# Late norms moved into the first layer slots, and a reordered last drain, in a one-core attention and FFN kernel

## The chip, the cores and the metric

The kernel runs on one core of one Trainium2 chip. The metric is the device time of one execution in microseconds (us), median of several runs. The core has TensorE (PE, its weight loads are listed apart as PEld), VectorE (DVE), ScalarE (ACT), GpSimd (POOL) and SyncE (SP), which here issues most of the DMAs. Each engine works through its own instruction list in order and waits on semaphores for the others.

## The reference, cut to what matters

The input x has 4 batches of 512 tokens of width 128. First comes one attention block with 16 heads, then six layers of local attention and FFN:

```python
x = x + attention(layernorm(x), ...)          # ends in its own layernorm: layernorm(out @ Wo, g, b)
y = layernorm(x)
for i in range(6):
    y = local_attention(shift_tokens(y), ...) + y        # 16 heads, windows of 32 tokens
    y = ffn(shift_tokens(y), ...) + y                    # (a * gelu(gate)) @ W2, after a layernorm
return x + y
```

`shift_tokens` takes the second half of the channels from the token before. The FFN's inner width is 341, in three chunks of 128, 128 and 85.

## The kernel before

Everything stays on the chip; x and y are two SBUF tensors of 16 tiles (4 batches, 4 tiles of 128 tokens). `stage_a` computes the first attention, `stage_b` the six layers, and a last small block adds x and y. Each is a block of its own, and all engines meet between blocks.

**Stage A.** A loop over g handles one pair of heads of one batch in each step. Nine steps after a batch's first pair, `project_out` (PE, L718) multiplies the four tiles by Wo, `copy_out` (ACT, L788) copies each to `att`, and `out_norm(b, r)` (DVE, L898) does the two norms of the batch in pieces r = 1 to 11, one piece in each step: statistics of `att` (r 1 to 4), the product with the norm's gain (5), the inverse deviation by Newton steps (6, the helper at L177), the sum into x (7), and the same again for y = layernorm(x) (8 to 11). The pieces of batches 0 to 2 lie beside later steps. Those of batch 3 come when there is no later step: the loop runs on to `LAST` = 45 for them.

**Stage B.** A batch of a layer is number i, from 0 to 23 (i = 4 * layer + batch), and a tile is (i, t). `pipeline` (L1051) runs the slots (i, t), i to 26. In one slot different tiles are at different steps:

- (i, t) itself: `project` (four matrices of 512 columns, L1072), `square`, `rotate`, `add`, sums of squares, `seeds` (DVE, L1413), then `newton` (POOL, L1550) and `normalize_k` (POOL, L1571)
- one slot later: `turn_qk` (PE, L1085) and `copy_qk` (ACT); two slots later: `mask_scores`, `scores` (PE), `row_max` (DVE, L1449, ending in the small instruction L1458), `exponentials` (ACT, L1300); three: `row_sums` (DVE), `normalize_p` (POOL, L1578), `turn_p` (DVE), `mix` (PE, L1126); four: `copy_z` (ACT, L1293), `attend` (PE, L1142), `add_attention` (DVE, L1477), which adds to y and counts up `resid`
- the FFN of batch i: three transfers `shift_y` (SP, L1613) once all four tiles have been added, `moments` and `newton` in slot (i+2, 0), `layernorm` (ACT, L1317) in (i+2, 1), `turn_xn`, `copy_xn` and `expand` chunk 0 in (i+2, 2), chunk 1 in (i+2, 3), chunk 2 in (i+3, 0), `contract` (PE, L1201) and `add_ffn` (DVE, L1492) in (i+3, 1). After each `expand` come `gelu` (ACT, L1310) and `gate` (DVE, L1483).

PSUM has eight banks: PJ and TR (banks 0 to 3, of which `mix` also takes all four as Z), SC (4, 5) and OB (6, 7). `attend`, `expand` and `contract` share OB: `attend` writes OB[0], `expand` writes both, `contract` and `turn_xn` write OB[1]. So in a slot with an FFN chunk, `attend` waits for that chunk's gelu:

```python
if f:
    pe.wait_ge(ge_ev, 3 * f[0] + f[1] + 1)
```

The gelu and the exponentials need different function tables of ScalarE; `load_table` (L1349) loads gelu's ahead of each gelu and exp's behind it, by a one-element activation.

Slots with i = 24 to 26 have no new tile: they finish the last tiles and FFNs 21, 22 and 23. There `attend` of batch 23 runs in slots (24, 0) to (24, 3), in this order with the FFN chunks of batches 21 and 22; FFN 23 needs all four tiles of batch 23.

Of the kernel before, what the change touches and what calls it, by code (L numbers as in the profile page):

```python
# [1 line left out]

# [12 lines left out]
P = 128  # L15
# [60 lines left out]
def build(nc, a, out):  # L76

    ctx = ExitStack()
    with ctx:
# [14 lines left out]
        tab = keep("tab", [P, 2 * TSZ])  # L94
        tab_base = keep("tab_base", [P, NT, 4, DH])
        ins = dict(a)
        with ExitStack() as front:
            stage_a(nc, front, banks, ins, bias_rows, x, ident, identb, masks, y, W, WF, tab, tab_base)
        with ExitStack() as back:
            stage_b(nc, back, banks, ins, out, x, ident, identb, masks, y, W, WF, tab, tab_base)  # L100
# [27 lines left out]
ATTN_DMAS = 2 + 2  # L128

# [59 lines left out]
SEED_STEPS = 3  # L189
POOL_NEWTON = 4  # L190
# [4 lines left out]
def stage_a(nc, ctx, banks, a, bias_rows, x, ident, identb, masks, y, W, WF, tab, tab_base):  # L195
# [32 lines left out]
    og = sb("og", [P, P])  # L228
    ob = sb("ob", [P, P])
    stats = sb("stats", [P, TILES, 6])  # L230
    mv = sb("mv", [P, TILES, 2])
    rs = sb("rs", [P, TILES])
    rt = sb("rt", [P, 3, TILES])
# [40 lines left out]
    with nc.Block() as block:  # L274
# [291 lines left out]
    att = sb("att", [P, NT, P])  # L566
# [11 lines left out]
    s_sub, p_exp, n_exp, p_norm, small, tail, w_read, shifted, x_ob, b_sum = (sem("a_" + n) for n in (  # L578
        "scores_biased", "p_exp", "null_exp", "p_normed", "row_sums", "tail", "wo_copied", "null_shifted",
        "ob_added", "residual_added"))  # L580
# [10 lines left out]
    LAST = PAIRS * (NB - 1) + WO_AT + 12  # L591
# [41 lines left out]
    with nc.Block() as block:  # L633
# [197 lines left out]
        def _(dve):  # L831
# [53 lines left out]
            def moments(lo):  # L885

                for t in range(lo, lo + NT):
                    last = dve.bn_aggr(mv[:, t, :], stats[:, t, :])
                step(last)
                step(dve.tensor_scalar(rt[:, 2, lo:lo + NT], mv[:, lo:lo + NT, 1], EPS, None, ALU.add))  # L890

            def inverse_deviation(lo, first, end):

                cols = slice(lo, lo + NT)
                for make in rsqrt_steps(dve, rt[:, 2, cols], rs[:, cols], rt[:, 0, cols], rt[:, 1, cols])[first:end]:
                    step(make())

            def out_norm(b, r):  # L898

                xb = x[:, b * NT:(b + 1) * NT, :]  # L900
                if 1 <= r <= NT:
                    dve.wait_ge(w_read, NT * b + r)
                    step(dve.bn_stats(stats[:, r - 1, :], att[:, r - 1, :]))
                if r == 4:
                    moments(0)
                if r == 5:
                    for t in range(NT):
                        last = dve.scalar_tensor_tensor(att[:, t, :], att[:, t, :], mv[:, t, 0:1], og[:, :],
                                                        ALU.subtract, ALU.mult)
                    step(last)  # L910
                    inverse_deviation(0, 0, 2)
                if r == 6:
                    inverse_deviation(0, 2, RSQRT_STEPS)
                if r == 7:
                    dve.wait_ge(x_ob, b + 1)
                    for t in range(NT):
                        last = dve.scalar_tensor_tensor(xb[:, t, :], att[:, t, :], rs[:, t:t + 1], xb[:, t, :],
                                                        ALU.mult, ALU.add)
                    last.then_inc(b_sum, 1)
                if r == 8:  # L920
                    dve.wait_ge(b_sum, b + 1)
                    for t in range(NT):
                        last = dve.bn_stats(stats[:, NT + t, :], xb[:, t, :])
                    step(last)
                if r == 9:
                    moments(NT)
                    inverse_deviation(NT, 0, 2)
                if r == 10:
                    inverse_deviation(NT, 2, RSQRT_STEPS)
                if r == 11:  # L930
                    for t in range(NT):
                        c = b * NTOK + t * P
                        last = dve.tensor_scalar(y[:, c:c + P], xb[:, t, :], mv[:, NT + t, 0:1],
                                                 rs[:, NT + t:NT + t + 1], ALU.subtract, ALU.mult)
                    step(last)

            for g in range(LAST):
                if g < G:
                    biased(g)
                    null_shift(g)  # L940
                if 1 <= g < G + 1:
                    copy_turned(g - 1, 1)
                for b in range(NB):
                    out_norm(b, g - WO_AT - PAIRS * b)
                if g < G:
                    sums(g)
                if 1 <= g < G + 1:
                    copy_turned(g - 1, 3)
                    copy_turned(g - 1, 4)


def stage_b(nc, ctx, banks, a, out, x, ident, identb, masks, y, W, WF, tab, tab_base):
# [53 lines left out]
    xs_ld, wa_ld, wf_ld = (sem(n) for n in ("xs_loaded", "attn_weights", "ffn_weights"))  # L1006
# [15 lines left out]
    def y_cols(i, off, n, rows=slice(0, P)):  # L1022
        base = (i % NB) * NTOK + off
        return y[rows, base:base + n]

# [17 lines left out]
    def expand_after(k):  # L1043
        return 2 if k == 0 else 1

# [11 lines left out]
    with nc.Block() as block:  # L1057
        @block.tensor
        def _(pe):
# [82 lines left out]
            def attend(i, t, f, fold):  # L1142
# [6 lines left out]
                if f:  # L1149
                    pe.wait_ge(ge_ev, 3 * f[0] + f[1] + 1)  # L1150
# [36 lines left out]
            def expand(i, k, g):  # L1187
# [8 lines left out]
                for s, bank in ((1, OB[0]), (0, OB[1])):  # L1196
# [18 lines left out]
            def slot(i, t):  # L1215
                g = NT * i + t
                f, fold = ffn_at(i, t), fold_at(i, t)
                for j in range(4):
# [7 lines left out]
                    if t == 2 and j == 0 and live(i - 2):  # L1226
# [3 lines left out]
                    if t == 1 and j == 1 and live(i - 3):  # L1230
                        contract(i - 3, g)
                    if f and j == expand_after(f[1]):
                        expand(*f, g)
# [4 lines left out]
                if live(i, t, 4):  # L1238
                    attend(*lagged(i, t, 4), f, fold)
                if f:  # L1240
                    pe.wait_ge(gtd, 3 * f[0] + f[1] + 1)
                if t == 1:
                    wait(pe, yd, i - 2)
                if live(i):
                    wait(pe, xw_ev, g)
# [3 lines left out]
                if live(i, t, 3):  # L1249
                    mix(*lagged(i, t, 3))  # L1250

# [3 lines left out]
        def _(act):  # L1255
# [54 lines left out]
            def gelu(i, k):  # L1310
# [3 lines left out]
                act.activation(gel[0:n, k % 2, :], OB[0][0:n, :], ACT.Gelu,  # L1314
# [34 lines left out]
            def load_table(n, kind):  # L1349


                wait(act, tables_in, 2 * n + kind)
# [5 lines left out]
            def slot(i, t):  # L1358
                f, fold = ffn_at(i, t), fold_at(i, t)
                if live(i, t, 4):  # L1360
                    copy_z(*lagged(i, t, 4))
                for j in range(4):
# [4 lines left out]
                    if t == 2 and j == 0 and live(i - 2):  # L1367
# [5 lines left out]
                    if t == 1 and j == 1 and live(i - 2):  # L1373
                        layernorm(i - 2)
                    if f and j == expand_after(f[1]):
                        load_table(3 * f[0] + f[1], 0)
# [299 lines left out]
```

## Time and profile before

Three runs: 2158.58 us median (2149.32, 2158.58, 2159.91). The profiled execution took 2152.22 us; its span is 2150.4 us and its mean granted TensorE clock 0.984.

| engine | busy us | share of the span |
|---|---|---|
| PE | 1909.9 | 89% |
| PEld | 1273.0 | 59% |
| ACT | 1712.7 | 80% |
| DVE | 1640.3 | 76% |
| POOL | 1359.6 | 63% |

Stage A ends at about 407 us, the layers' last new tile is in work at 2058 us, and the last transfer lands close to the end. In the timeline's rows the columns are start (us), duration (us), engine, line, operation, out<-in, shapes and count, and in brackets how long the engine had been idle and what released it. In the windows' rows they are the stretch, its length, busy us (and instructions) of PE, PEld, DVE, ACT and POOL, the granted TensorE clock (1.00 is 2.4 GHz, 0.50 is 1.2 GHz), the DMA engines' busy share and GB/s.

### The profile page before, as it was taken

How to read it: one execution, taken by the hardware profiler on the slowest of the kernel's cores; microseconds unless marked ns; L12 is line 12 of the kernel's file. 1: busy time of each engine (PE TensorE's matmuls, PEld its weight loads, DVE VectorE, ACT ScalarE, POOL GpSimd, SP SyncE). 2: the span in 40 equal slices, each digit the busy share in tenths (PEclk: the TensorE clock that was granted, in tenths of full speed). 3: DMA queues.
4: the chain of work that ended last, by engine and by line, in shares of the span. 5: the costliest groups of instructions: out<-in, count | busy, mean ns of one | idle time of the engine just before them, and what ended most of it. 6: DMA issues, size and time to landing. Idle time of an engine off the chain costs nothing. (4 is left out here: it accounts for less than half of the span.)

```text
span 2150.4 us, 61371 instructions
## 1 busy us (share of the span) xinstructions
PE 1909.9 (89%) x23634; PEld 1273.0 (59%) x23634; DVE 1640.3 (76%) x3047; ACT 1712.7 (80%) x4261; POOL 1359.6 (63%) x2268
## 2 busy tenths in 40 slices
PE   5899998678999999999999999999999999999984
PEld 4455655445666566656666566656666666666662
DVE  4567777578887888787888888888778788888851
ACT  3676676267888888888888988888889888898874
POOL 0555555367776666767667766676666776676640
PEclk9999999889999999999999999999999999999997
DMA  4100000100001000010000010000100000000000
GB/s 129 67 1 1 1 1 1 41 2 6 3 17 48 7 2 7 17 47 5 4 7 17 9 41 7 7 17 2 48 7 7 5 14 7 7 7 2 7 7 25
DMA packets 53050, 35.21 MB, mean 16 GB/s; under 512 B 35716, under 2 KB 48392, under 8 KB 51992
## 3 DMA queue, kind: packets, MB, share of 16 engines
q1 hardware_dynamic: 50152, 29.00, 4.7%
q8 instruction: 191, 3.13, 0.5%
q10 hardware_dynamic: 2608, 2.26, 0.3%
q14 instruction: 99, 0.81, 0.1%
HBM read 23.88 MB, written 1.09 MB: 12 GB/s over the span
## 5 line engine op out<-in xcount | busy, mean ns | idle before, releaser
L1400 DVE TENSOR_TENSOR b_rot<-bank,tab 128x1024 f32<-128x1024 f32 x384 | 465.7, 1219 | 290.6 <-ACT b_sq L1278 288.8
L1547 POOL TENSOR_TENSOR b_qk<-b_rot 128x512 f32<-128x512 f32 x384 | 477.9, 1277 | 9.2 <-DVE b_rot L1400 9.2
L1306 ACT ACTIVATE b_pr<-bank,b_nb,b_rn 128x64 f32<-128x64 f32 x1536 | 461.0, 405 | 5.9 <-DVE b_nb L1458 5.3
L1082 PE MATMUL bank<-W,b_xT 128*128 128x512 f32 x768 | 406.0, 611 | 10.1 <-DVE b_rot L1400 2.2
L1154 PE MATMUL bank<-b_vo,b_zT 128*128 128x128 f32 x3072 | 366.3, 278 | 52.7 <-ACT b_gel L1314 35.1
L1154 PEld LDWEIGHTS bank<-b_vo,b_zT 128*128 128x128 f32 x3072 | 351.9, 192 | 72.2 <-issue 72.2
L1560 POOL TENSOR_TENSOR b_nt<-b_rn 128x32 f32<-128x32 f32 (+2 forms) x294 | 70.8, 241 | 442.7 <-DVE b_rn L1430 427.3
L1278 ACT ACTIVATE b_sq<-bank 128x512 f32<-128x512 f32 x384 | 232.3, 605 | 72.7 <-PE bank L1082 67.9
L1095 PEld LDWEIGHTS bank<-ident,b_qk 128*128 128x128 f32 x1536 | 185.1, 141 | 170.3 <-issue 136.3
L643 POOL TENSOR_TENSOR pr<-pr,rinv 128x128 f32<-128x128 f32 (+3 forms) x256 | 175.1, 721 | 141.3 <-DVE rinv L866 141.3
L1095 PE MATMUL bank<-ident,b_qk 128*128 128x128 f32 x1536 | 235.3, 276 | 8.8 <-POOL b_qk L1576 8.4
L1138 PE MATMUL bank<-b_pT,b_xw 32*128 32x512 f32 x1536 | 194.2, 619 | 44.0 <-DVE b_pT L1474 43.9
L1409 DVE TENSOR_REDUCE b_ssq<-b_sq 128x16 f32<-128x1024 f32 x192 | 220.7, 1187 | 0.0
L1297 ACT ACTIVATE b_zT<-bank 128x512 f32<-128x512 f32 x384 | 198.0, 607 | 17.7 <-PE bank L1138 17.3
L1576 POOL TENSOR_TENSOR b_qk<-b_qk,b_rn 128x512 f32<-128x512 f32 x192 | 196.4, 1044 | 5.8
L798 ACT ACTIVATE pr<-pr,negm 128x256 f32<-128x256 f32 (+3 forms) x256 | 140.2, 550 | 67.2 <-DVE negm L842 67.2
L1120 PEld LDWEIGHTS bank<-b_kT,b_qT 64*32 64x32 f32 x12288 | 134.8, 106 | 98.7 <-issue 98.6
L1581 POOL TENSOR_TENSOR b_pr<-b_pr,b_rinv 128x1024 f32<-128x1024 f32 x96 | 182.7, 1903 | 6.5 <-DVE b_rinv L1467 6.5
L1353 ACT ACT_TABLE_LOAD x144 | 184.8, 1283 | 2.6
L1120 PE MATMUL bank<-b_kT,b_qT 64*32 64x64 f32 x12288 | 167.4, 225 | 2.7 <-issue 2.5
L842 DVE CUSTOM_DVE_ANT_0 pr<-bank,bias,nsn 128x256 f32<-128x256 f32 (+3 forms) x256 | 125.6, 547 | 56.7 <-PE bank L679 56.7
L1458 DVE SCALAR_TENSOR_TENSOR b_nb<-b_mx,b_rn 128x8 f32<-128x8 f32 x192 | 159.8, 832 | 6.6
(175 smaller groups left out, 3054.9 us busy)
## 6 DMA issues: line engine op xcount, KB each, us to landing
W<-in_L_ffn_Wqkv SPq DMA_DIRECT2D x6, 1536.0 KB, 6.8
bias<-bias_rows SPq DMA_DIRECT2D x4, 1024.0 KB, 9.5
W<-in_L_ffn_Wo SPq DMA_DIRECT2D x6, 512.0 KB, 7.0
b_xs<-y SPq DMA_DIRECT2D x24, 128.0 KB
b_xs<-y SPq DMA_DIRECT2D x24, 127.0 KB
out<-x SPq DMA_DIRECT2D x4, 256.0 KB, 2.6
WF<-in_L_ffn_W SPq DMA_DIRECT2D x3, 341.0 KB
b_WF_odd<-in_L_ffn_W SPq DMA_DIRECT2D x3, 341.0 KB
```

The lines of the kernel that those rows point to most:

```text
L1082: pe.matmul(PJ[j % 2][:, :], xT[:, WIN + t * P:WIN + (t + 1) * P], cols(W, i, WSZ, O_QKV + 512 * j, 512), start=True, stop=True).then_inc( ...
L1095: last = pe.transpose(TR[j % 2][:, q * P:(q + 1) * P], qk[:, t % 2, j, q * P:(q + 1) * P], ident[:, :])
L1120: last = pe.matmul(SC[e][rows, q * 2 * WIN:(q + 1) * 2 * WIN], qT[half, t % 2, q, rows], kT[half, q, at:at + 2 * WIN], start=False, stop=True,
L1138: last = pe.matmul(Z[w][:, :].rearrange("p (h n) -> p h n", h=HEADS), xw[rows, t, back, :], pT[rows, :, 1 - back, :], start=back == 0, sto ...
L1154: last = pe.matmul(OB[0][:, 0:P], zT[:, h, :], vo[:, (i // NB) % 2, h, :], start=h == 0, stop=h == HEADS - 1)
L1278: act.activation(sq[:, j, :], PJ[j % 2][:, :], ACT.Square).then_inc(sq_ev, 1)
L1297: act.activation(zT[:, :, WIN * w:WIN * w + WIN], Z[w][:, :].rearrange("p (h n) -> p h n", h=HEADS), ACT.Copy).then_inc(z_ev, 1)
L1306: last = act.activation(pr[:, t % 2, q, e, :], SC[e][:, 2 * WIN * q:2 * WIN * (q + 1)], ACT.Exp, bias=nb[:, e, q:q + 1], scale=rn[:, t, h: ...
L1400: dve.tensor_tensor(rot2[:, j, :, :].rearrange("p k (h d) -> p k h d", d=DH), PJ[j % 2][:, :].rearrange("p (h d) -> p h d", d=DH).unsqueez ...
L1409: dve.tensor_reduce(ssq[:, t % 2, HEADS * part:HEADS * (part + 1)], sq[:, 2 * part:2 * part + 2, :].rearrange("p j (h d) -> p (j h) d", d=DH),
L1547: pool.tensor_tensor(halves(qk[:, t % 2, j, :]), halves(rot2[:, j, 0, :]), halves(rot2[:, j, 1, :])[:, :, ::-1, :], ALU.add).then_inc(adde ...
L1576: pool.tensor_tensor(half, half, scale, ALU.mult).then_inc(normd, 1)
```

## The change

- The pieces r = 4 to 11 of batch 3's two norms go from stage A's last steps into the first eight slots of stage B, on DVE between `row_sums` and the first `rotate`. Stage A's loop ends eight steps earlier. POOL's `copy_y` of batch 3 waits for them in slot (2, 3).
- `shift_y` issues its transfers tile by tile, as each tile has been added: eleven small ones in place of three.
- In slots with i of 24 and more, PE does `attend` and `mix` first and then `turn_xn`, `expand` and `contract`; ACT does its gelus, `layernorm` and `copy_xn` last, gelu of chunk 2 one slot later, behind `layernorm`, and without `load_table`; DVE does `gate` and `add_ffn` last, that of chunk 2 one slot later.
- The FFN of batch 23 takes a pair of banks of its own for each chunk (OB, PJ, TR), without the wait for the gate of the chunk before.
- The last block is gone. POOL adds y to x for batches 20 to 23 (`sum_x`), `add_ffn` of these adds to x, and SP stores each batch when its `add_ffn` is done.

```diff
+NORM_LATE, NORM_PIECES = 4, 12
-    LAST = PAIRS * (NB - 1) + WO_AT + 12
+    LAST = PAIRS * (NB - 1) + WO_AT + NT
...
                 for b in range(NB):
-                    out_norm(b, g - WO_AT - PAIRS * b)
+                    r = g - WO_AT - PAIRS * b
+                    if b < NB - 1 or r < NORM_LATE:
+                        out_norm(b, r)
...
+    def ffn_banks(i, k):
+        pair = (OB, PJ, TR)[k] if i == BATCHES - 1 else OB
+        return pair[1], pair[0]
...
-            def attend(i, t, f, fold):
+            def attend(i, t, f, fold, ending):
                 if f:
-                    pe.wait_ge(ge_ev, 3 * f[0] + f[1] + 1)
+                    pe.wait_ge(ge_ev, 3 * f[0] + f[1] + (0 if ending else 1))
+                if ending and t == 1:
+                    pe.wait_ge(ge_ev, 3 * (i - 2) + 3)
...
-            def expand(i, k, g):
+            def expand(i, k, g, ending):
-                wait(pe, resid, done(g - 4))
-                wait(pe, gtd, 3 * i + k)
+                wait(pe, resid, done(g - 3 if ending else g - 4))
+                if i < BATCHES - 1 or k == 0:
+                    wait(pe, gtd, 3 * i + k)
...
             def slot(i, t):                                    # PE
+                ending = i >= BATCHES
-                    if t == 2 and j == 0 and live(i - 2):
+                    if t == 2 and j == 0 and live(i - 2) and not ending:
                         turn_xn(i - 2, g)
...
                 if live(i, t, 3):
                     mix(*lagged(i, t, 3))
+                if ending and t == 2 and live(i - 2):
+                    wait(pe, yd, i - 2)
+                    turn_xn(i - 2, g)
+                if ending and f:
+                    expand(*f, g, True)
+                if ending and t == 1 and live(i - 3):
+                    contract(i - 3, g)
...
+                if ending:                                     # ACT, at the end of the slot
+                    if t == 1 and live(i - 2):
+                        layernorm(i - 2)
+                    if t == 2 and live(i - 2):
+                        copy_xn(i - 2)
+                    if t == 1 and live(i - 3):
+                        gelu(i - 3, 2)
+                    if t >= 2 and f:
+                        gelu(*f)
...
+                if i >= BATCHES - NB:                          # DVE, add_ffn
+                    dve.wait_ge(summed, i - (BATCHES - NB) + 1)
+                    rows = x_cols(i)
...
                 if live(i, t, 3):                              # DVE, slot
                     row_sums(*lagged(i, t, 3))
+                late = NORM_LATE + NT * i + t
+                if late < NORM_PIECES:
+                    out_norm(NB - 1, late)
...
+                if ending:                                     # DVE, at the end of the slot
+                    if t == 1 and live(i - 3):
+                        gate(i - 3, 2)
+                        add_ffn(i - 3)
+                    if t >= 2 and f:
+                        gate(*f)
...
+            def sum_x(i):                                      # POOL, end of slot (i + 2, 1)
+                pool.wait_ge(resid, NT * i + NT)
+                pool.tensor_tensor(x_cols(i), x_cols(i), y_cols(i, 0, NTOK), ALU.add).then_inc(summed, 1)
...
-                wait(sp, resid, NT * i + NT)
                 wait(sp, xnd, i)
-                sp.dma_start(xs[:, :, 0:DH], rows(slice(0, P))[:, :, 0:DH]).then_inc(xs_ld, 16)
-                sp.dma_start(xs[1:P, :, DH:P], rows(slice(0, P - 1))[:, :, DH:P]).then_inc(xs_ld, 16)
-                sp.dma_start(xs[0:1, 1:NT, DH:P], ...).then_inc(xs_ld, 16)
+                for t in range(NT):
+                    wait(sp, resid, NT * i + t + 1)
+                    rows = y_cols(i, t * P, P)
+                    sp.dma_start(xs[:, t, 0:DH], rows[:, 0:DH]).then_inc(xs_ld, 16)
+                    sp.dma_start(xs[1:P, t, DH:P], rows[0:P - 1, DH:P]).then_inc(xs_ld, 16)
+                    if t + 1 < NT:
+                        sp.dma_start(xs[0:1, t + 1, DH:P], rows[P - 1:P, DH:P]).then_inc(xs_ld, 16)
```

## Rows read from the trace of the kernel before

**Rows 1.** Timeline, the end of stage A and the first layer product.

```profile
396.24 0.28 ACT L791 ACTIVATE att<-bank 128x128 f32<-128x128 f32 x1 [2.12 <-PE bank L727]
...
405.79 1.11 DVE L933 TENSOR_SCALAR y<-x,mv,rs 128x128 f32<-128x128 f32 x4
...
409.09 0.45 PE L1065 MATMUL bank<-ident,b_yc 128*128 128x128 f32 x1 [12.89 <-POOL b_yc L1540]
```

**Rows 2.** Timeline, slot (0, 3): the first rotate.

```profile
455.65 1.23 DVE L1400 TENSOR_TENSOR b_rot<-bank,tab 128x1024 f32<-128x1024 f32 x1 [2.84 <-ACT b_sq L1278]
```

**Rows 3.** Line L1458, 192 instructions: duration in ns, least, median, most.

```profile
L1458 DVE SCALAR_TENSOR_TENSOR b_nb<-b_mx,b_rn x192: 166/806/1915, 439.5 to 2078.4; 128x8 f32<-128x8 f32 x192
```

**Rows 4.** Timeline, one of newton's instructions, and a long one beside L1458.

```profile
451.48 0.24 POOL L1560 TENSOR_TENSOR b_nt<-b_rn 128x32 f32<-128x32 f32 x1 [3.01 <-DVE b_rn L1430]
...
2075.83 1.90 POOL L1581 TENSOR_TENSOR b_pr<-b_pr,b_rinv 128x1024 f32<-128x1024 f32 x1
...
2076.18 1.57 DVE L1458 SCALAR_TENSOR_TENSOR b_nb<-b_mx,b_rn 128x8 f32<-128x8 f32 x1
```

**Rows 5.** The page, part 5: POOL's sum of 512 columns.

```profile
L1547 POOL TENSOR_TENSOR b_qk<-b_rot 128x512 f32<-128x512 f32 x384 | 477.9, 1277 | 9.2 <-DVE b_rot L1400 9.2
```

**Rows 6.** Timeline of the drain, slots (24, 0) to (24, 2).

```profile
2061.31 1.88 PE L1198 MATMUL bank<-b_hT,b_WF_odd 128*85 128x512 f32 x4
...
2062.13 1.28 ACT L1353 ACT_TABLE_LOAD   x1
...
2066.41 5.32 PE L1154 MATMUL bank<-b_vo,b_zT 128*128 128x128 f32 x32 [0.35 <-ACT b_gel L1314]
...
2071.66 2.00 PE L1138 MATMUL bank<-b_pT,b_xw 32*128 32x512 f32 x16
...
2073.93 1.48 PE L1120 MATMUL bank<-b_kT,b_qT 64*32 64x64 f32 x128
...
2075.45 0.69 DVE L1453 TENSOR_REDUCE b_mx<-bank 128x8 f32<-128x512 f32 x1 [0.99 <-PE bank L1120]
...
2075.91 1.65 ACT L1322 ACTIVATE b_xn<-b_xs,b_nmean,b_rn 128x128 f32<-128x128 f32 x4
...
2077.78 4.84 ACT L1306 ACTIVATE b_pr<-bank,b_nb,b_rn 128x64 f32<-128x64 f32 x16 [0.22 <-DVE b_nb L1458]
...
2078.12 3.74 PE L1154 MATMUL bank<-b_vo,b_zT 128*128 128x128 f32 x32
...
2079.07 1.23 DVE L1474 STREAM_TRANSPOSE b_pT<-b_pr 128x1024 f32<-128x1024 f32 x1
...
2082.66 1.22 DVE L1463 TENSOR_REDUCE b_rsum<-b_pr 128x16 f32<-128x1024 f32 x1 [0.47 <-ACT b_pr L1306]
...
2083.86 2.06 ACT L1297 ACTIVATE b_zT<-bank 128x512 f32<-128x512 f32 x4 [1.23 <-PE bank L1138]
```

**Rows 7.** Windows: the granted clock while PE has nothing to do.

```profile
2115.00:2120.00 5.00, 0.00 (x0) 0.00 (x0) 2.60 (x14) 0.00 (x0) 1.39 (x7) 0.50 0.01 1
```

**Rows 8.** Timeline from the last attention tile to the end.

```profile
2105.12 0.29 DVE L1481 TENSOR_TENSOR y<-bank,y 128x128 f32<-128x128 f32 x1 [3.21 <-PE bank L1154]
...
2115.86 0.87 DVE L1438 BATCH_NORM_STATS2 b_stats<-b_xs 128x6 f32<-128x128 f32 x4 [6.78 <-DMA b_xs<-y]
...
2125.49 3.78 PE L1198 MATMUL bank<-b_hT,b_WF_odd 128*128 128x512 f32 x4 [0.93 <-ACT b_hT L1331]
...
2138.98 0.75 DVE L1489 SCALAR_TENSOR_TENSOR b_gT<-bank,b_WF_odd,b_gel 85x512 f32<-85x512 f32 x1 [2.85 <-ACT b_gel L1314]
...
2139.82 2.92 PE L1208 MATMUL bank<-b_WF_odd,b_gT 128*128 128x128 f32 x24 [1.63 <-DVE b_gT L1489]
...
2142.78 0.69 DVE L1495 TENSOR_TENSOR y<-bank,y 128x512 f32<-128x512 f32 x1 [3.05 <-PE bank L1208]
2144.24 2.50 DVE L1652 TENSOR_TENSOR x<-x,y 128x512 f32<-128x512 f32 x4 [0.77 <-PEq L1057]
```

**Rows 9.** Windows: the DMA engines while the shifted copy of batch 23 is under way.

```profile
2112.00:2113.00 1.00, 0.10 (x1) 0.00 (x0) 0.00 (x0) 0.00 (x0) 0.00 (x0) 1.00 0.08 18
```

More of the change, by code:

```diff
@@ L1 @@
 from contextlib import ExitStack
+from itertools import count
 import numpy as np
@@ L94, in build @@
         tab = keep("tab", [P, 2 * TSZ])
+        att = keep("att", [P, NT, P])
+        og = keep("og", [P, P])
+        stats = keep("stats", [P, TILES, 6])
+        mv = keep("mv", [P, TILES, 2])
+        rs = keep("rs", [P, TILES])
+        rt = keep("rt", [P, 3, TILES])
+        w_read, x_ob, b_sum = (ctx.enter_context(nc.semaphore("a_" + n)) for n in (
+            "wo_copied", "ob_added", "residual_added"))
+        norm = (x, y, att, og, stats, mv, rs, rt, w_read, x_ob, b_sum)
         tab_base = keep("tab_base", [P, NT, 4, DH])
@@ L97, in build @@
         with ExitStack() as front:
[L98 removed]
+            stage_a(nc, front, banks, ins, bias_rows, x, ident, identb, masks, y, W, WF, tab, tab_base, norm)
         with ExitStack() as back:
[L100 removed]
+            stage_b(nc, back, banks, ins, out, x, ident, identb, masks, y, W, WF, tab, tab_base, norm)
 def wait(eng, sem, value):
@@ L197, in sb, with stage_a @@
+def stage_a(nc, ctx, banks, a, bias_rows, x, ident, identb, masks, y, W, WF, tab, tab_base, norm):
+    _, _, att, og, stats, mv, rs, rt, w_read, x_ob, b_sum = norm
     def sb(name, shape, dt=F32):
@@ L883, in _ @@
             step = Chain(dve, tail)
[L885 to L896, printed above, removed]
@@ L949, in _, with stage_b @@
                     copy_turned(g - 1, 4)
-def stage_b(nc, ctx, banks, a, out, x, ident, identb, masks, y, W, WF, tab, tab_base):
+def stage_b(nc, ctx, banks, a, out, x, ident, identb, masks, y, W, WF, tab, tab_base, norm):
     def sb(name, shape, dt=F32):
@@ L1229, in slot @@
                         turn_qk(*lagged(i, t, 1), j)
-                    if t == 1 and j == 1 and live(i - 3):
+                    if t == 1 and j == 1 and live(i - 3) and not ending:
                         contract(i - 3, g)
-                    if f and j == expand_after(f[1]):
-                        expand(*f, g)
+                    if f and j == expand_after(f[1]) and not ending:
+                        expand(*f, g, False)
                     if fold and j == 1:
@@ L1366, in slot @@
                         square(i, t, j)
-                    if t == 2 and j == 0 and live(i - 2):
+                    if t == 2 and j == 0 and live(i - 2) and not ending:
                         copy_xn(i - 2)
@@ L1515, in slot @@
                     row_max(*lagged(i, t, 2), 1)
-                if f:
+                ending = i >= BATCHES
+                if f and not ending:
                     gate(*f)
-                if t == 1 and live(i - 3):
+                if t == 1 and live(i - 3) and not ending:
                     add_ffn(i - 3)
@@ L1603, in slot @@
                         normalize_k(i, t, j)
+                if t == 1 and live(i - 2) and i - 2 >= BATCHES - NB:
+                    sum_x(i - 2)
                 layer = i // NB + 1
```

171 lines of the change are left out of this document (91 added, 80 removed).

## The prediction

> **What bounds the kernel now.** I read the page first, then the timeline at both ends of stage B, then windows there. On the page all four compute engines are busy for most of the span, and nothing in the long middle is touched but the last layer's POOL work and the size of SP's transfers; so the time must come from the ends. At the first end ACT's last copy of stage A ends at 396.24 + 0.28 = 396.52, DVE works on alone until 405.79 + 1.11 = 406.90, and the first layer product starts at 409.09 [rows 1]: 10.4 us in which one engine does a serial norm. At the other end the last tile's attention is added at 2105.12 + 0.29 = 2105.41; then FFN 23 runs as one chain to the last sum at 2144.24 + 2.50 = 2146.74 [rows 8], and the span ends at 2150.4. The reader is to see in that chain a wait for a transfer (6.78 idle before the statistics at 2115.86), and matrix products at half clock: the expand at 2125.49 takes 3.78, the like one at 2061.31 1.88 [rows 6, 8]. Before it PE stood idle and the granted clock was 0.50, the lower level [rows 7].
>
> **First end.** Stage A's blocks now end with ACT's copy at 396.5 instead of DVE's 406.9: **-10.4**. What comes back is what the eight pieces cost where they now stand. They are the same instructions, 10.4 us of DVE over eight slots, 1 to 2 us each. Their cover is DVE's wait ahead of the first rotate, 2.84 us in slot (0, 3) [rows 2]. If that cover holds and POOL is not held up, the cost is 0; if no piece were covered, 10.4. There is one thing to weigh. The small instruction L1458, two inputs from SBUF, takes 0.17 us at best but 0.81 in the median [rows 3], and at 2076.18 it ends at 2077.75, just as POOL's instruction ends, 2075.83 + 1.90 = 2077.73 [rows 4]. So it waits out POOL. Of the pieces, two times nine Newton steps and eight larger products have two inputs from SBUF, and they stand right behind the seeds, where POOL runs its own Newton steps of 0.24 [rows 4]. Each of the 26 can wait for a part of 0.24, and POOL's steps, which the next turn of q and k needs, can wait for 0.16 to 0.3 of DVE's. If every one of the 26 held the chain for 0.24 it would be 6.2 us; if DVE's gaps take all of it, 0. I take **+3** (0 to 8), nearer to 0, since half of the pieces stand behind a 1.2 us row sum [rows 6] and so meet only the later part of POOL's steps.
>
> The Trainium skill ("SBUF — State Buffer", section "SBUF: two separate sides") says that VectorE, with two SBUF inputs, and GpSimd take a shared port pair as an exclusive lock for a whole instruction, and the loser blocks. By that rule, which speaks against moving norms beside POOL's work, the upper value of 6.2 would hold; the pair of rows at 2076 agrees with the rule, and no row shows how a chain of small steps fares.
>
> **Middle.** POOL gets `sum_x` twice in live slots, (22, 1) and (23, 1), each 512 columns: 1.28 by its like instruction [rows 5], behind `normalize_k`, ahead of the next slot's copy and `normalize_p`. POOL has idle time before its Newton steps, 3.01 in the row [rows 4], so 0 to 2.6; I take **+1**. The eleven transfers of `shift_y` in place of three hide in live slots: there is a slot between the last addition and the statistics. No new wait lies in a live slot but `copy_y` of batch 3, four slots behind.
>
> **Drain, attention.** Slot (24, 0): `attend` of (23, 0) no longer waits for gelu, 0.35 earlier [rows 6]; but the expand of FFN 21 (1.88) now stands behind it and `mix`, ahead of the scores of (23, 3). These end at 2073.93 + 1.48 = 2075.4 before, so at 2075.4 - 0.35 + 1.9 = 2077.0. Then row maximum 0.69, L1458 0.17 (POOL idle there), exponentials 4.84 [rows 3, 6]: 2082.8. And here a wait grows: `attend` of (23, 1) must wait for gelu (21, 2), which ACT now does last in the slot, behind these exponentials, the layernorm of 22 (1.65) and a table load (1.28) [rows 6]. With gelu at 0.7, `attend` starts at 2086.5 instead of 2078.12: 8.4 late, PE idle for 9.5 of it. After such idling the clock is low [rows 7]; `attend` takes 3.74 at the high level and 7.5 at the low one; 5.32 is the row in which the clock changes [rows 6]. I take 5.7: 2092.2. Next `mix` 2.00 and `contract` 2.92: 2097.1, `attend` (23, 2) 3.74: 2100.9. On DVE the row sums of (23, 3) stand behind gate and add_ffn of 21, which ends at 2097.1 + 0.8; 1.22 and a reciprocal, POOL's 1.90, turn_p 1.23, and `mix` (23, 3) starts at 2102.8 [rows 4, 6, 8]. It ends at 2104.8; turn_xn and copy_xn of 22 take 1.5 (an estimate, 0.7 each like gate's 512 columns); expand 1.88 to 3.78, say 2.8; gelu 0.7; `copy_z` 2.06, which ACT does only after gelu; `attend` (23, 3) 3.74 to 7.5, say 4.6; addition 0.29 [rows 6, 8]. Sum: 2116.8. Attention first would be **11.4 us later**, not earlier.
>
> **Drain, FFN 23.** From the addition to the statistics it took 10.45 [rows 8]. In that wait the DMA engines moved 18 GB/s at a share of 0.08, about one engine of sixteen [rows 9]; the shifted copy of 127 rows is 130 kB, which is 7.2 us at that rate. A quarter of it is 1.8, so 10.45 - 5.4 = 5.0; less, as the two other copies shrink too: I take 4.5 (3.8; 10.45 if the time is a fixed one per transfer). Statistics at 2121.3. From there to the first expand it was 2125.49 - 2115.86 = 9.63 [rows 8]. Into this comes what was done in the wait before: ACT does gelu (22, 2) only behind the layernorm of 23, and then gate 0.75, `contract` 2.92, add_ffn 0.69 must end ahead of `turn_xn` [rows 8], with gelu 0.7 and hand-overs 5.3; `contract` follows some 8 us of idle PE, at low clock in part, +1.9. First expand at 2138.1. Three expands on three pairs of banks at 1.88, back to back: 2143.8 (at low clock up to 5.7 more); gelu and gate 1.4, `contract` 2.92, add_ffn 0.69: 2148.9. No last block: no 0.77 and 2.50 of sums [rows 8]. From the last sum to the end of the span it took 3.7 for four batches; for one I take 3.2 (2.5 to 3.7). End at 2152.1 instead of 2150.4: **+1.7**. With the clock high throughout (1.9 less at the first attend, 0.9 and 0.9 after, 1.9 at contract) it is -3.9; with low clock in the three expands as well, +7.4.
>
> The Trainium skill ("DMA: Bandwidth & Descriptors", section "Why a DMA increments its semaphore by 16 and not by 1") has it that a copy of 127 partitions runs on one engine, by the largest divisor up to 16. Shares of 0.08 agree; by the rule the smaller copies still use one engine, so the quarter holds, and the other end, 10.45, falls away.
>
> **Sum.** -10.4 + 3 + 1 + 1.7 = -4.7 us against the profiled execution's 2152.2 (1.8 more than its span): 2147.5. That one lies 6.4 under the median of the three runs, which spread over 10.6; over the four executions the mean is 2155.0. I put the sum on that: **2150**.
>
> **Rivals.**
> 1. The drain gains too. For it: the expand, gate and table hand-overs of FFN 23 and the last block go, and if exponentials end early or the clock stays high the drain is -4 or better and the norms are free: -10.4 + 0 + 0 - 3.9 = -14.3, 2141 on the same base. Against: the wait for gelu (21, 2) is in the order of ACT's instructions, whatever the clock. Chance 0.22.
> 2. Slower: the low clock in the whole drain. Place: from `attend` (23, 1) on. If PE's pauses never let the clock rise, two more attends (+3.8 and +2.9), two mixes (+2 each), `contract` of 21 (+2.9), expand (+1), three expands (+5.7) and the last contract (+2.9) are added, 23 in all, less what lies beside DVE's path, some 4: -4.7 + 19 = +14, 2169. Against it: `attend` at 2078.12 ran at the high level, 3.74, a few us after one of 5.32 [rows 6]. It decides against the kernel from 5 us upward, all else as in the sum. With less of it but dearer norms the end is the same. Chance 0.10.
> 3. The late norms are not hidden: each piece adds its length to its slot, the cover being smaller than it looks, or POOL's port. Then +10.4 for 3: +2.7, 2158. Chance 0.10.
>
> **How the numbers follow.** Forecast 0.58, rivals 0.22, 0.10, 0.10. A difference under 0.5% (10.8 us) can't be told from no change here. The forecast and rival 3 lie within it, with some of the forecast's lower edge (0.06) going to faster; rival 1 is faster, rival 2 slower, each with a little given to the middle: faster 0.26, same 0.65, slower 0.09. Range: 2139 (rival 1 and 2 us) to 2161 (rival 3, and the median as base).
>
> **What would show it.** In the changed kernel's timeline: the first layer product about 10.4 earlier; the pieces' two-input steps longer than 0.16 beside POOL's Newton steps; at `attend` (23, 1) a pause of PE of some 9 us, released by ACT's gelu; the last attention tile added some 22 us behind it or more; statistics of batch 23 4 to 5 us after the last addition; `contract` of 22 behind the layernorm of 23; three expands without pauses. Wrong would be: `attend` (23, 1) at about 2078 less the shift, or first slots longer by more than 5 us.

## The result, and the profile after

The changed kernel takes **2145.09 us** median (2142.36 to 2148.83) against 2155.35 (2149.32 to 2160.96) of the kernel before in the same comparison, ten runs each: ratio 0.9951, 95% interval 0.9939 to 0.9962, 10.3 us less. That is 0.49%, just inside the 0.5% below which the prediction saw no change. The profiled execution took 2143.58 with a span of 2141.4, 9.0 less than the 2150.4 before.

The first end, in the timeline of the changed kernel (columns as in the rows of before):

```profile
395.88 0.28 ACT L856 ACTIVATE att<-bank 128x128 f32<-128x128 f32 x1 [2.12 <-PE bank L792]
...
398.11 0.30 PE L1093 MATMUL bank<-ident,b_yc 128*128 128x128 f32 x1 [2.27 <-POOL b_yc L1611]
```

They answer to [rows 1]: ACT's last copy is where it was, and the first layer product starts 2.2 us behind the start of that copy, not 12.9.

A late piece in a slot, VectorE's steps (L193 to L195) beside GpSimd's own Newton steps; and line L194 over the whole trace, 24 of its 30 in stage A and 6 in the late pieces (least, median, most in ns):

```profile
423.49 0.16 DVE L193 TENSOR_TENSOR rt<-rs 128x4 f32<-128x4 f32 x1
423.66 0.24 POOL L1631 TENSOR_TENSOR b_nt<-b_rn 128x32 f32<-128x32 f32 x1 [1.63 <-DVE b_rn L1486]
423.68 0.24 DVE L194 SCALAR_TENSOR_TENSOR rt<-rt 128x4 f32<-128x4 f32 x1
423.95 0.16 DVE L195 SCALAR_TENSOR_TENSOR rs<-rt,rs 128x4 f32<-128x4 f32 x1
423.98 0.26 POOL L1633 TENSOR_TENSOR b_nt<-b_nt,b_ssq 128x32 f32<-128x32 f32 x1
424.15 0.16 DVE L193 TENSOR_TENSOR rt<-rs 128x4 f32<-128x4 f32 x1
```

```profile
L194 DVE SCALAR_TENSOR_TENSOR rt<-rt x30: 161/162/236, 11.4 to 490.8; 128x4 f32<-128x4 f32 x30
```

The step at 423.68 starts just behind a GpSimd step and ends with it, 0.24 in place of 0.16; the next takes 0.16 again. So does the one at 424.15, though it starts 0.09 before the GpSimd step of 423.98 ends.

The drain, in the timeline of the changed kernel from the last exponentials on. Slot (24, 0) begins with the mask product at 2046.07 (2058.56 before); times behind that point are what can be compared:

```profile
2064.95 4.84 ACT L1346 ACTIVATE b_pr<-bank,b_nb,b_rn 128x64 f32<-128x64 f32 x16 [2.46 <-DVE b_nb L1514]
...
2069.60 1.72 ACT L1362 ACTIVATE b_xn<-b_xs,b_nmean,b_rn 128x128 f32<-128x128 f32 x4
2071.34 1.28 ACT L1354 ACT_TABLE_LOAD   x1
2072.63 0.68 ACT L1354 ACTIVATE b_gel<-bank,b_WF_odd 85x512 f32<-85x512 f32 x1
...
2073.46 6.68 PE L1184 MATMUL bank<-b_vo,b_zT 128*128 128x128 f32 x32 [9.47 <-ACT b_gel L1354]
...
2098.73 5.46 PE L1184 MATMUL bank<-b_vo,b_zT 128*128 128x128 f32 x32 [2.73 <-ACT b_zT L1337]
...
2104.23 0.29 DVE L1537 TENSOR_TENSOR y<-bank,y 128x128 f32<-128x128 f32 x1 [6.72 <-PE bank L1184]
...
2108.49 0.87 DVE L1494 BATCH_NORM_STATS2 b_stats<-b_xs 128x6 f32<-128x128 f32 x4 [0.25 <-DMA b_xs<-y]
...
2114.35 1.65 ACT L1362 ACTIVATE b_xn<-b_xs,b_nmean,b_rn 128x128 f32<-128x128 f32 x4 [6.90 <-POOL b_nmean L1640]
...
2115.91 0.67 ACT L1354 ACTIVATE b_gel<-bank,b_WF_odd 85x512 f32<-85x512 f32 x1
...
2117.41 5.49 PE L1240 MATMUL bank<-b_WF_odd,b_gT 128*128 128x128 f32 x24 [7.10 <-DVE b_gT L1545]
...
2122.94 0.69 DVE L1554 TENSOR_TENSOR x<-bank,x 128x512 f32<-128x512 f32 x1 [5.58 <-PE bank L1240]
...
2125.73 7.86 PE L1230 MATMUL bank<-b_hT,b_WF_odd 128*128 128x512 f32 x12 [0.93 <-ACT b_hT L1371]
...
2138.13 0.69 DVE L1554 TENSOR_TENSOR x<-bank,x 128x512 f32<-128x512 f32 x1 [3.04 <-PE bank L1240]
```

Two chains are to be read here. On ACT: exponentials, layernorm, table load and gelu follow without a gap, and only then does `attend` (23, 1) start, after 9.47 us of idle PE. Then at 2114.35: layernorm of 23, gelu (22, 2), and `contract` of 22 after 7.10 us of idle PE. Windows of the same trace at those places (columns as before, the clock is the third figure from the end):

```profile
2074.00:2080.00 6.00, 6.00 (x32) 5.95 (x30) 0.00 (x0) 0.00 (x0) 0.00 (x0) 0.54 0.03 6
...
2117.00:2123.00 6.00, 5.49 (x24) 5.20 (x24) 0.42 (x2) 0.00 (x0) 0.00 (x0) 0.50 0.00 0
2126.00:2134.00 8.00, 7.59 (x12) 2.72 (x12) 1.50 (x2) 1.75 (x3) 0.00 (x0) 0.71 0.00 0
```

Both products that follow these pauses run at or near the lower level, and the three expands are at it for part of their time.

Four marks in each trace split the span. Front is the start of the first layer product; middle runs from there to the first mask product of slot (24, 0); drain from there to the end of the span. The third column is the first product to the key normalization of slot (3, 0), which holds all eight pieces.

| kernel | front | to slot (3, 0) | middle | drain | span |
|---|---|---|---|---|---|
| before | 409.09 | 211.99 | 1649.47 | 91.84 | 2150.4 |
| after | 398.11 | 207.10 | 1647.96 | 95.33 | 2141.4 |
| e1_front | 396.85 | 210.09 | 1652.32 | 90.73 | 2139.9 |
| e2_drain | 407.20 | 211.69 | 1654.93 | 94.77 | 2156.9 |
| e8_before_warm | 407.00 | 210.31 | 1653.16 | 91.04 | 2151.2 |
| e9_no_pieces | 396.23 | 210.40 | 1652.90 | 92.47 | 2141.6 |
| e3_gelu21 | 398.20 | 207.86 | 1650.09 | 82.61 | 2130.9 |
| e4_gelu22 | 395.88 | 210.03 | 1652.83 | 86.29 | 2135.0 |
| e6_three | 396.54 | 210.17 | 1652.70 | 102.76 | 2152.0 |
| e7_warm_drain | 398.53 | 206.76 | 1648.32 | 88.45 | 2135.3 |
| e5_both | 395.10 | 209.00 | 1651.76 | 73.44 | 2120.3 |
| e10_attn_first | 395.44 | 210.31 | 1650.92 | 68.34 | 2114.7 |

The runs after the first two rows are the experiments below; e3_gelu21, e4_gelu22, e6_three, e7_warm_drain, e8_before_warm and e9_no_pieces are one execution each. The middle differs by 4.9 us between traces of the same code there (1647.96 in the changed kernel, 1652.83 in e4_gelu22, whose edit lies in the drain) and by 7.0 over all twelve, so one profile's middle can't price an edit of 1 us.

### The profile page after: what moved, and what is told of

Read it like the earlier page. It is cut to its first block, busy times and chain, and to the rows that moved or that the text cites. A ratio compares the mean times of both kernels' runs of the same rounds, so it can differ in the third digit from the quotient of the medians.

```text
span 2141.4 us, 61525 instructions
## 1 busy us (share of the span) xinstructions
PE 1910.3 (89%) x23634; PEld 1278.1 (60%) x23634; DVE 1628.8 (76%) x3043; ACT 1692.8 (79%) x4234; POOL 1365.0 (64%) x2272
## 4 chain that ended last, share of the span: by engine, by line
PE 47%; ACT 16%; issue 9%; DVE 7%; POOL 1%; DMA 0%; DVEq 0%; SPq 0%; ACTq 0%; POOLq 0%
PE bank L1110 12%; PE bank L1148 7%; ACT b_pr L1346 6%; PE bank L1166 6%; PE bank L1230 6%; PE bank L1184 5%; PE bank L1123 5%; ACT b_sq L1318 3%; PE bank L1240 3%; DVE b_pT L1530 2%; ACT b_gel L1354 2%; PE bank L1137 2%; ACT L1395 2%; DVE b_mx L1509 2%; ACT b_kT L1331 1%
## 5 line engine op out<-in xcount | busy, mean ns | idle before, releaser
L1331 ACT ACTIVATE b_qT<-bank 128x512 f32<-128x512 f32 x192 | 114.0, 594 | 59.4 <-PE bank L1123 59.4
```

## The experiments

**The two halves apart.** e1_front is the changed kernel with the old drain, the three transfers and the last block; only the late norms are kept. e2_drain keeps the new drain alone:

```diff
 # e2_drain, against the changed kernel
-    LAST = PAIRS * (NB - 1) + WO_AT + NT
+    LAST = PAIRS * (NB - 1) + WO_AT + 12
...
-                    if b < NB - 1 or r < NORM_LATE:
-                        out_norm(b, r)
+                    out_norm(b, r)
...
-                late = NORM_LATE + NT * i + t
-                if late < NORM_PIECES:
-                    out_norm(NB - 1, late)
...
-                if (i, t) == (NB - 1, 0):
-                    pool.wait_ge(late_norm, LATE_NORM_STEPS)
```

> The late norms in the first slots alone, with the drain, the three transfers and the last block as in the kernel before. My theory: the first end gives the whole gain and more, since the changed kernel's slots ran 12.5 us ahead at slot (24, 0): the time falls by 12 to 13 us, the drain takes 91.8 us from the first mask product of slot (24, 0) to the end, as before. Rival, the sum on record (front and middle -6.4, drain +1.7): a fall of 7 us or less.

> The drain of the change alone (order, three pairs of banks, transfers tile by tile, no last block), with the norms of batch 3 at the end of stage A as before. My theory: the drain takes 95.3 us instead of 91.8, so the time rises by 3 to 4 us. Rival, that the drain gains and something in the first end loses: a fall of 2 us or more.

Measured: e1_front 2141.93 (2135.56 to 2143.16), ratio 0.9922 (0.9900 to 0.9944); e2_drain 2158.04 (2155.64 to 2160.94), ratio 1.0009 (0.9998 to 1.0020). The late norms bring the whole gain, and the new drain gives some back. The time of e2_drain does not show that by itself, as its interval holds 1; the marks do: the three traces with the new drain have 92.47 to 95.33, the three with the old one 90.73 to 91.84. The medians differ from the same comparison's 2155.56 by -13.6 (12 to 13 was expected) and +2.5 (3 to 4), together -11.1, near the -10.3 of both. No interplay of the halves shows, though it would have to be large to show: the interval of e1_front alone runs from -21.6 to -12.1 us.

**The pieces themselves.** e9_no_pieces leaves pieces 5 to 10 of the last batch's norms out (two of the eight remain), so its time is that of less work. e8_before_warm is the kernel before with 84 products on PE that nothing reads, behind stage A's last one, to see whether the first slots are shorter only because PE has no long pause ahead of them:

```diff
 # e9_no_pieces, against the changed kernel
-                if late < NORM_PIECES:
+                if late in (NORM_LATE, NORM_PIECES - 1):
...
-                    pool.wait_ge(late_norm, LATE_NORM_STEPS)
+                    pool.wait_ge(late_norm, 4)
 # e8_before_warm, against the kernel before
+            pe.wait_ge(s_sub, 8 * G)
+            for _ in range(84):
+                pe.transpose(banks[0][:, 0:P], ident[:, :], ident[:, :])
```

> The changed kernel with only the first and the last of the eight pieces in stage B: pieces 5 to 10 of the last batch's norms are left out, so y of batch 3 is not the reference's. Theory: the pieces are covered, and slot (3, 0) comes within 1 us of where it is in the changed kernel (553.6). Rival, the term of the prediction: each delays its slot, 3 us in all, and slot (3, 0) comes 2 to 4 us earlier.

> The kernel before, with 84 transposes of the identity on PE behind stage A's last product (some 10 us that PE would stand idle), into a bank that nobody reads. Theory: the 1 to 3 us by which the changed kernel's first slots are faster beyond the 10.4 come from a clock that did not fall in the shorter pause; then here the first product starts at 409.1 as before, but slot (3, 0) is 1 to 3 us earlier against the kernel before. Rival: they come from elsewhere in the change, and the marks stay within 0.5 us of those of the kernel before.

Measured: without six of the pieces the kernel takes 2143.35, and slot (3, 0) comes 210.40 behind the first product. The eight traces of the third column that have all eight pieces lie between 206.76 and 210.31. So the pieces cost nothing that shows. (The 553.6 of the expectation is the key normalization of slot (2, 1) in the changed kernel, 553.55 from the span's start. This run has 553.75 there, and at slot (3, 0) 606.63 for 605.21: later, not earlier.) Where their time goes can be seen at two rotates, first without the pieces, in e9_no_pieces, then with them, in e1_front:

```profile
432.42 1.23 DVE L1456 TENSOR_TENSOR b_rot<-bank,tab 128x1024 f32<-128x1024 f32 x1 [4.90 <-ACT b_sq L1318]
...
442.10 1.23 DVE L1456 TENSOR_TENSOR b_rot<-bank,tab 128x1024 f32<-128x1024 f32 x1 [2.77 <-ACT b_sq L1318]
```

```profile
432.91 1.23 DVE L1455 TENSOR_TENSOR b_rot<-bank,tab 128x1024 f32<-128x1024 f32 x1 [3.40 <-ACT b_sq L1317]
...
442.55 1.22 DVE L1455 TENSOR_TENSOR b_rot<-bank,tab 128x1024 f32<-128x1024 f32 x1 [1.69 <-ACT b_sq L1317]
```

The first of each pair is the last rotate of slot (0, 2), the second the first of slot (0, 3). In both places VectorE's wait shrinks by 1.1 to 1.5 us, and the rotate is no later behind the first product.

The warm front reaches slot (3, 0) at 210.31 in place of 211.99, 1.7 less, as expected, and its time is 2152.99. But by slot (2, 0) the gain is 0.4 (144.11 against 144.51), and its first product stood at 407.00, not at the 409.1 expected, as it did without these products in e2_drain (407.20). So what the clock is worth at this end stays below what two traces can tell.

**The two waits.** e3_gelu21 moves gelu (21, 2) ahead of the last exponentials, e4_gelu22 moves gelu (22, 2) ahead of the layernorm of 23, and e5_both does both:

```diff
 # e3_gelu21 (and e5_both): ACT, ahead of the slot's exponentials
+                if (i, t) == (BATCHES, 1):
+                    gelu(i - 3, 2)
                 if live(i, t, 2):
...
 # its old place, in e3_gelu21 alone
-                    if t == 1 and live(i - 3):
+                    if t == 1 and live(i - 3) and i != BATCHES:
                         gelu(i - 3, 2)
...
 # e4_gelu22 (and e5_both)
                 if ending:
+                    if (i, t) == (BATCHES + 1, 1):
+                        gelu(i - 3, 2)
                     if t == 1 and live(i - 2):
                         layernorm(i - 2)
...
```

> The changed kernel with ACT's gelu of chunk 2 of FFN 21 ahead of the last exponentials instead of behind them and the layernorm of 22 (one more table load). Theory, that the wait of attend (23, 1) for this gelu is what makes the drain's attention late: attend (23, 1) starts some 9 us earlier, within 1 us behind the last scores, at the high clock, and the drain takes 84 to 87 us instead of 95.3. Rival, that the exponentials of (23, 3) or DVE's order are what counts: attention's last tile is added less than 3 us earlier.

> The changed kernel with ACT's gelu of chunk 2 of FFN 22 ahead of the layernorm of 23 instead of behind it. Theory, that contract of 22 then runs beside POOL's Newton steps instead of in the chain: turn_xn of 23 follows the layernorm at once, 6 to 8 us earlier, and the drain takes 86 to 90 us instead of 95.3. Rival: DVE's statistics and add_ffn now meet, and less than 3 us are gained.

> Both of ACT's waits taken out of the changed kernel at once: gelu (21, 2) ahead of the exponentials of (23, 3), and gelu (22, 2) ahead of the layernorm of batch 23. Each alone took 12.7 and 9.0 us from the drain (95.33 to 82.61 and 86.29, from the first mask product of slot (24, 0) to the end of the span). Theory (two separate pauses of PE, one ahead of attend (23, 1), one ahead of contract 22): the savings add, drain 73 to 76, time 2121 to 2129. Rival (the two share a pause or a low clock, so that the second saving is partly in the first): drain 79 to 82, time 2129 to 2134.

Measured: 2133.15 with a drain of 82.61, under the 84 to 87 expected; 2137.18 with 86.29; both 2119.68 (2117.84 to 2122.44), ratio 0.9844 (0.9829 to 0.9858), drain 73.44. The timeline of e3_gelu21 where the wait was:

```profile
2065.06 1.28 ACT L1354 ACT_TABLE_LOAD   x1
2066.35 0.68 ACT L1354 ACTIVATE b_gel<-bank,b_WF_odd 85x512 f32<-85x512 f32 x1
...
2067.18 3.81 PE L1184 MATMUL bank<-b_vo,b_zT 128*128 128x128 f32 x32 [0.64 <-ACT b_gel L1354]
```

and that of e4_gelu22 at `contract` of 22:

```profile
2113.07 0.68 ACT L1354 ACTIVATE b_gel<-bank,b_WF_odd 85x512 f32<-85x512 f32 x1 [2.89 <-PE bank L1230]
...
2114.59 2.94 PE L1240 MATMUL bank<-b_WF_odd,b_gT 128*128 128x128 f32 x24 [1.56 <-DVE b_gT L1547]
...
2117.05 1.65 ACT L1362 ACTIVATE b_xn<-b_xs,b_nmean,b_rn 128x128 f32<-128x128 f32 x4 [3.30 <-POOL b_nmean L1642]
```

`attend` (23, 1) now waits 0.64 instead of 9.47 and takes 3.81 instead of 6.68; `contract` waits 1.56 instead of 7.10, takes 2.94 instead of 5.49, and ends at 2117.53 while the layernorm of 23 runs. In e3_gelu21 the last attention tile is added 46.7 behind the mask product instead of 58.2, so its rival falls too. The savings, 12.7 and 9.0, add to 21.8; both together save 21.9. That they agree so closely is in part luck, since these are single traces and the same drain code gave 92.47 to 95.33: against the mean of 94.2 the savings are 11.6, 7.9 and 20.8. Either way the drain of 73.44 is that of two separate pauses (73 to 76 expected), each a wait plus the clock lost in it, and not that of a shared one (79 to 82). The time came 1.3 under the 2121 to 2129 expected.

**The clock apart from the wait.** e7_warm_drain leaves the order as it is and gives PE products that nothing reads in the two pauses, 72 ahead of `attend` (23, 1) and 52 ahead of `contract` of 22:

```diff
+                    for _ in range(72):
+                        pe.transpose(PJ[0][:, 0:P], ident[:, :], ident[:, :])
...
+                if (i, t) == (BATCHES + 1, 1):
+                    for _ in range(52):
+                        pe.transpose(PJ[0][:, 0:P], ident[:, :], ident[:, :])
```

> The changed kernel with transposes of the identity on PE in two pauses of the drain (72 ahead of attend (23, 1), 52 ahead of contract 22), into a bank that nobody reads there. Theory, that the low clock after a pause costs 6 to 8 us of the drain: attend (23, 1) takes 3.7 instead of 6.7, contract 22 2.9 instead of 5.5, the three expands 5.7 instead of 7.9, and the drain takes 87 to 90 us. Rival, that the clock does not follow what PE does: they take what they took, and the drain stays at 95.

Measured: 2137.49, drain 88.45, 6.9 less. Two lines of its timeline, with two windows over the same products:

```profile
2074.00 3.84 PE L1186 MATMUL bank<-b_vo,b_zT 128*128 128x128 f32 x32 [1.51 <-ACT b_gel L1359]
...
2115.07 2.94 PE L1242 MATMUL bank<-b_WF_odd,b_gT 128*128 128x128 f32 x24 [1.40 <-DVE b_gT L1550]
```

```profile
2074.00:2078.00 4.00, 4.00 (x36) 3.88 (x40) 0.13 (x1) 0.00 (x0) 0.00 (x0) 1.00 0.05 11
...
2115.00:2118.00 3.00, 2.93 (x24) 2.75 (x24) 0.02 (x1) 0.00 (x0) 0.00 (x0) 1.00 0.00 0
```

With PE busy in the pauses both products have the higher level and save 2.84 and 2.55; the expands save 0.74 (7.12 for 7.86, where 5.7 was expected). That is 6.1 of the 6.9. The waits remain, since `attend` still starts at 27.2 behind the mask product.

**The transfers.** e6_three goes back to three transfers for each batch, all else as in the changed kernel:

```diff
-SHIFT_DMAS = 3 * NT - 1
+SHIFT_DMAS = 3
...
+                wait(sp, resid, NT * i + NT)
-                for t in range(NT):
-                    wait(sp, resid, NT * i + t + 1)
```

> The changed kernel with shift_y's three transfers once four tiles are added, as before. Theory: the statistics of batch 23 come 10.4 us after the last addition instead of 4.0, and the drain takes 101 to 102 us. Rival, that the time from addition to statistics is a fixed one of a transfer, or that POOL and PE would not be ready sooner: the drain stays at 95 to 96.

Measured: 2154.98, drain 102.76. The last addition and the statistics behind it, and a window in that wait:

```profile
2108.38 0.29 DVE L1537 TENSOR_TENSOR y<-bank,y 128x128 f32<-128x128 f32 x1 [6.72 <-PE bank L1184]
...
2119.26 0.87 DVE L1494 BATCH_NORM_STATS2 b_stats<-b_xs 128x6 f32<-128x128 f32 x4 [6.87 <-DMA b_xs<-y]
```

```profile
2112.00:2115.00 3.00, 1.92 (x4) 0.53 (x4) 0.39 (x1) 0.00 (x0) 0.00 (x0) 1.00 0.06 15
```

From the end of the addition to the statistics it takes 10.6, as in [rows 8], against 3.97 with the quarters; and the DMA engines are as idle as in [rows 9]. The quarters are worth 6.6 between these two marks; the whole drain is 7.4 longer, a little more than the 101 to 102 expected. The three pairs of banks and the missing last block were not run apart.

**Attention first without the waits.** e10_attn_first keeps the late norms, the quarter transfers and the missing last block. Slots (24, 0) and (24, 1) are in the old order, with the FFN of 21 beside the attention; then comes the rest of the attention, and FFN 22 and 23 use three bank pairs:

```diff
+    def tail(i, t):
+        return i > BATCHES or i == BATCHES and t >= 2
...
-        pair = (OB, PJ, TR)[k] if i == BATCHES - 1 else OB
+        pair = (SC, PJ, TR)[k] if i >= BATCHES - 2 else OB
...
+                    if (i, t) == (BATCHES, 3):
+                        attend(*lagged(i, t, 4), None, None, False)
+                        expand(i - 2, 1, g, False)
+                        expand(i - 2, 2, g, False)
```

> Late norms, four quarter transfers and no last block as in the changed kernel, but another drain: slots (24, 0) and (24, 1) in the order of the kernel before (so FFN 21 is done beside attention), then the attention of batch 23 first, the expands of FFN 22 behind it in the wait for the transfer, and FFN 22 and 23 on three pairs of banks. Theory (what costs the new drain its gain is only the place of gelu (21, 2) and gelu (22, 2) in ACT's order; attention first itself is a gain once no gelu stands ahead of it): last attention addition at 30 to 35 us behind the first mask product of slot (24, 0) against 58 in the changed kernel and 47 in the kernel before, drain 63 to 68, time 2111 to 2118. Rival (the clock falls in the transfer's wait and in FFN 22 and 23 at the end, and takes back what is won): drain 72 to 78, time 2120 to 2127.

Measured: 2117.52 (2113.97 to 2118.57), ratio 0.9830 (0.9813 to 0.9846), faster than both kernels; drain 68.34. Its timeline:

```profile
2066.04 3.74 PE L1188 MATMUL bank<-b_vo,b_zT 128*128 128x128 f32 x32
...
2073.89 3.84 PE L1188 MATMUL bank<-b_vo,b_zT 128*128 128x128 f32 x32 [1.60 <-ACT b_zT L1367]
...
2077.56 1.88 PE L1241 MATMUL bank<-b_hT,b_WF_odd 128*128 128x512 f32 x4
...
2079.37 2.00 PE L1170 MATMUL bank<-b_pT,b_xw 32*128 32x512 f32 x16
...
2083.56 3.84 PE L1188 MATMUL bank<-b_vo,b_zT 128*128 128x128 f32 x32 [2.19 <-ACT b_zT L1367]
...
2094.57 4.50 PE L1251 MATMUL bank<-b_WF_odd,b_gT 128*128 128x128 f32 x24 [3.74 <-DVE b_gT L1584]
...
2101.44 5.42 PE L1241 MATMUL bank<-b_hT,b_WF_odd 128*128 128x512 f32 x12 [0.93 <-ACT b_hT L1401]
```

```profile
2073.53 1.25 DVE L1569 STREAM_TRANSPOSE b_pT<-b_pr 128x1024 f32<-128x1024 f32 x1 [2.02 <-POOL b_pr L1700]
...
2087.43 0.29 DVE L1576 TENSOR_TENSOR y<-bank,y 128x128 f32<-128x128 f32 x1 [9.38 <-PE bank L1188]
```

The attends of (23, 1) to (23, 3) run at the higher level, and `contract` of 22, 4.50 with a part at the lower one, runs beside the norm of 23 instead of behind it. The time is inside the expectation and the drain just above its 63 to 68. One number was clearly missed: the last addition comes 41.1 behind the mask product, not 30 to 35. The rows show a part of why. The turn of the last weights is over at 2073.53 + 1.25 = 2074.78, but `mix` (23, 3) stands in PE's order behind `attend` (23, 2) and an expand, and starts at 2079.37. Whether it would start 4.6 us earlier in another order was not tried, and even that would leave 36.5.

## Why the prediction was right, and where its sizes were off

The forecast was 2150 with the first end as the gain and the drain giving a little back; the time came 4.9 under it, inside the range, and the ratio's interval holds the line between the same and faster. The range is 22 us wide and takes in rivals 1 and 3, so the time alone confirms little; what decides are the terms.

**First end, -10.4: right.** By the profiled pair -11.0; over all traces the first product stands at 407.8 (three with the old front, 407.0 to 409.1) and 396.8 (nine with the new, 395.1 to 398.5), -11.0.

**Late pieces, +3: the step that failed, with 0 in its place.** The cover held, though not only at the first rotate, where the prediction looked: behind the piece shown, in slot (0, 2), the first rotate follows with no wait, and the wait ahead of the last rotate takes most of the piece up (4.90 in e9_no_pieces, 3.40 in e1_front). In slot (0, 3) it is the first rotate's, as in [rows 2] (2.77 and 1.69). What was mis-sized is the price of sharing with GpSimd. The prediction let each of 26 instructions wait for a part of 0.24; in the piece shown, three of nine steps were longer than 0.16, by 0.08, 0.04 and 0.07, and in the other such piece, from 489.35 on, two, by 0.04 and 0.07. The eight larger products took 1.22 and 1.13 for each four, against 1.14 in stage A of the kernel before. So a piece lost about 0.2 us at most, and a later wait took that too. The row pair that led to the term [rows 4] is a wait behind an instruction of 1.90; behind steps of 0.24 there is little to wait for.

The rule that the prediction weighed (the Trainium skill, "SBUF — State Buffer", section "SBUF: two separate sides": an exclusive lock, the one that starts first holds it for its whole instruction) agrees with the step that ended with GpSimd's at 423.90. The step at 424.15, which met a GpSimd step and took no longer, does not show it, and the 6.2 worked out from the rule does not come: 5 of 18 Newton steps were longer, none by more than 0.08.

**Middle, +1: 0.** The mean of the middle is 1652.5 over the three traces with the old front and 1651.1 over the nine new ones, and these spread too far to show 1 us. A shorter stretch does: both live `sum_x` lie between the mask products of slots (22, 1) and (24, 0), which are 118.92 apart before (1939.64 and 2058.56) and 118.90 after (1927.17 and 2046.07). The three traces without `sum_x` have 118.32 to 119.88 there, the nine with it 118.68 to 119.11.

**Drain, attention: right.** `attend` (23, 1) is 7.8 later behind the mask product than before, 8.4 predicted, released by gelu (21, 2) after 9.47 of idle PE, 9.5 predicted. The last attention tile is added 11.6 later, 11.4 predicted. Inside that two terms missed in opposite directions: the two attends after pauses took 6.68 and 5.46, not 5.7 and 4.6, and what lies between them took 1.1 less. e3_gelu21 shows the cause by taking it away.

**Drain, FFN 23: right in its order, its clock under-sized.** Addition to statistics 3.97 for 4.5. `contract` of 22 did come behind the layernorm of 23, and the first expand stands 79.66 behind the mask product (79.5 predicted), with `contract` at 5.49 for the 4.8 allowed. The three expands took 7.86 where 5.64 was taken: the low clock of that pause lasts into them, which the prediction had only as its worse end. From the last addition to the end of the span it was 2.6, not 3.2. In sum the drain is +3.5 in the profiled pair and +3.0 between the means of three traces each (91.2 and 94.2), for a predicted +1.7. By stretches the profiled pair has +11.6 up to the last attention addition (11.4 predicted), -6.5 from there to the statistics (-6.0), +7.6 to the first expand (+7.2), -4.9 to the last sum of FFN 23 (-7.2) and -4.4 behind it (-3.7): the one large miss is the clock in the expands.

**Sum.** -11.0 for the front, 0 to -1.4 in place of +4 for pieces and middle, +3.0 for the drain: -8.0 to -9.4. The ratio's interval is -13.1 to -8.2 us, with -10.3 between the medians; the rest is not assigned. The number alone would not have told the forecast from rival 1: -10.3 lies 5.6 from the forecast's -4.7 and 4.0 from the rival's -14.3. What tells them apart is that the drain lost.

**The rivals.** That the drain gains too needed an early end of the exponentials or a high clock; e7_warm_drain has the high clock at the first attend and at `contract` and a drain of 88.45, 2.8 under the mean of the old one, for the -3.9 of a high clock throughout; in the changed kernel the condition wasn't met. The low clock in the whole drain did not come: `attend` (23, 2) took 3.74. Rival 3, unhidden norms, is refuted by e9_no_pieces.

## What to carry to other kernels

Before an order is changed at the end of a pipeline, look up what each engine's queue does between a result and its reader: here one activation of 0.7 us, put last in ACT's slot twice, cost 12.7 and 9.0 us, and putting it first took the kernel further than the change itself (ratio 0.9844 for 0.9951). A wait that leaves PE idle can be paid twice, once for its length and once in the products behind it: `attend` (23, 1) came after 9.47 us of idle PE and took 2.84 us longer than with PE kept busy. A serial norm of 10 us at a stage's border was free here once it was cut into pieces of 1 to 2 us that waits of the same engine could take up.

## What the runs showed of the hardware

The clock that a product finds behind a pause is not the same from one execution to the next. With the same drain code and the same 9.47 of idle PE, `attend` (23, 1) took 6.68 in the changed kernel, and this in e9_no_pieces, where `attend` (23, 3) also ran at the higher level throughout:

```profile
2076.72 5.19 PE L1184 MATMUL bank<-b_vo,b_zT 128*128 128x128 f32 x32 [9.47 <-ACT b_gel L1354]
...
2101.81 3.84 PE L1184 MATMUL bank<-b_vo,b_zT 128*128 128x128 f32 x32 [2.73 <-ACT b_zT L1337]
```

That alone is 3.1 us, about the whole difference between its drain, 92.47, and the 95.33 of the changed kernel. Terms for the clock behind a pause should therefore stand in a sum as a span of a few us, and a single profile of a drain is not its price.
